# ScalarE's table sets loaded by hand in a perceiver layer: one set with Silu and Sin, one with Exp and Ln

## The chip, the cores and the metric

The kernel runs on the 8 cores of one Trainium2 chip. Every core runs the same program; two cores share one element of the batch and differ only in the half of the output columns that they make in the last stage. The time of a run is that of the slowest core, in microseconds (us) on the device; the time before is the median of 3 runs, 516.39 us (515.72 to 517.99).

## The reference

The input x has 4 batch elements of 128 tokens and 2048 features. Three blocks are added to it in turn, each on a layer norm of the running sum:

```
x = x + xattn(layernorm(x), ...)     # two sublayers over 512 x 4 channels
x = x + attn(layernorm(x), ...)      # 32 heads, 8 kv heads, weights as 4-bit codes with scales
x = x + ffn(layernorm(x), ...)       # 2048 x 2048, low-rank experts, top 2 of 16
```

Functions that ScalarE evaluates from a table stand in all three. The first block has a small attention, whose rotary embedding takes a sine and a cosine and whose softmax takes exponentials, and then a gated MLP over a context, `silu(gate) * up`. Each of these two sublayers writes its result back through the same formula:

```
delta = softplus(delta_low @ du_w.T + du_b);  A_neg = -softplus(A_logit)
A_bar = exp(delta * A_neg);  B_bar = (A_bar - 1) / (A_neg - eps) * B_proj
new = hs * [A_bar, 1] + out * [B_bar, delta * B_skip]
```

A softplus is computed as max(x, 0) + ln(1 + exp(-|x|)), so one write-back takes Abs, Exp, Ln and, for the decays A_bar, Exp again. The second block has a softmax, the third a softmax over 16 experts.

## The kernel before, in words

The program has four stages, each a function: `xattn_attention`, `xattn_mlp`, `grouped_query_attention` and `routed_ffn`. Within a stage every engine runs its own list of instructions, written out by hand in the order in which it issues them, and waits on semaphores. A stage ends in a barrier of all engines (L142), so the last engine to finish sets the start of the next stage.

Weights come as one stream of tiles of 128 x 512. SP loads two tiles at a time into a ring of 24 slots (`Weights.load`) and waits, before it refills a slot, until the tiles in it were used; a stage's list already loads tiles of the next stage. In all stages but the quantized attention a float32 tile is split into two parts: ScalarE rounds the high part (`high`, L221), VectorE or GpSimd subtracts it to get the low part (`low`, L230), and TensorE makes three matmuls with them (`product`, L245 to L247). There are 8 slots for parts, so `high` of a tile waits until the product eight tiles back is done. GpSimd takes every third tile and the first few of a stage. ScalarE also copies banks of PSUM and evaluates all functions.

ScalarE's functions are read from a table that has to be loaded ahead of them. In the kernel before, no line asks for a load; the compiler places one wherever the next function isn't in the set that is loaded. In the profile such a load has the line of the instruction behind it. Behind the first one there are none ahead of a Copy, an Identity or an Abs.

The places that the change touches, all in ScalarE's lists:

- `xattn_attention`, L755: nine DMA issues (the identity, positions, small tables), then copies of the turned input (L345), the high parts of the first eight tiles, the affine step of the read (L403, L412), the Sin for the rotary tables (L772), eight further high parts, copies of Q, K and V, the exponentials of the softmax (L783), and the write-back.
- The write-back, class `Write`: `scalar` (L476 to L489) makes the two softplus logarithms, one short (128 x 48, for A) and one long (128 x 512, for delta). VectorE's list `vector` begins at L507 with the short one, takes the long one at L514, makes three arguments (L518), for which ScalarE's `decays` makes three Exp (L494), and then goes on alone to the end of the stage.
- `xattn_mlp`, L993: four blocks of four gate and four up tiles. `silus(n)` (L1008) follows the twelfth high part counted from the block's start, VectorE's `units(n)` (L969) multiplies the result by up, and TensorE turns the product (L1050) between the next block's gate and up products, in the last block behind the side products. Later in the list `write.scalar` stands ahead of the last three high parts, and `write.decays` behind them.
- `grouped_query_attention`, L1559: copies of the turned input, then a long list of scaled copies.
- `routed_ffn`, L1987: the high part of the router weights (L1988), five high parts, the high parts of the turned input (L1993). VectorE makes the layer norm's scaling (L287, four times), the low part of the router (L1898) and of the input (L1902) for TensorE's first products (L2017, L2018).

Of the kernel before, what the change touches and what calls it, by code (L numbers as in the profile page):

```python
# [50 lines left out]
M_BLOCKS = M_HID // NT  # L51
# [26 lines left out]
KE = EXPERTS * RANK // P  # L78
F_BLOCKS = OWN // NT
F_TILES = F_BLOCKS * (KD + KE)  # L80


def f32(ap):
# [488 lines left out]
def xattn_attention(nc, env, t):  # L572
# [15 lines left out]
    with ExitStack() as ctx:  # L588
# [65 lines left out]
        @block.sync  # L654
        def _(sp):
            for c in range(4):
                cols = slice(c * NT, (c + 1) * NT)
                sp.dma_start(R[:, cols], t["x"][:, cols]).then_inc(x_loaded[c], 16)
            sp.dma_start(read_w[:, :, :],
                         t["a_read"]).then_inc(read.w_loaded, 16)  # L660
            st.load(sp, "a")

            sp.wait_ge(prob_turned, 4)
            sp.dma_start(read_w[:, :, :], t["m_read"]).then_inc(env["m_read_loaded"], 16)
# [87 lines left out]

        @block.scalar
        def _(act):
            act.dma_start(ident[:, :], t["ident"]).then_inc(ident_loaded, 16)  # L755
            act.dma_start(posi[:, :], t["pos"]).then_inc(pos_loaded, 16)
            act.dma_start(inv[:, :], t["x_inv"]).then_inc(pos_loaded, 16)
            for dst, src in ((gamma[:, :], t["a_gamma"]), (beta[:, :], t["a_beta"]), (mask[:, :], t["causal"]),
                             (side_w[:, :], t["a_side"]), (side_bias[:, :], t["a_side_bias"]), (DU[:, :], t["a_du"])):
                act.dma_start(dst, src).then_inc(small_loaded, 16)  # L760
            read.copy_x(act, banks[0:4], 0)
            for n in range(4):
                st.high(act, "a", n)
            read.read_sums(act, banks[4:8], 0)
            for n in range(4, PART_SLOTS):
                st.high(act, "a", n)
            act.wait_ge(small_loaded, SMALL)
            for o in range(A_OUTS):
                read.affine(act, banks[o], o, True)
                read.high_part(act, o)  # L770
            act.wait_ge(table_steps, 12)
            act.activation(sc[:, 0:2, :], sc[:, 0:2, :], ACT.Sin).then_inc(sin_done, 1)  # L772
            for n in range(PART_SLOTS, A_TILES):
                st.high(act, "a", n)
            for n in range(2):
                act.wait_ge(qk_turned, n + 1)
                act.activation((QT, KT)[n][:, :, :], blocks4(banks[n][:, :]), ACT.Copy).then_inc(qk_copied, 1)
            st.wait_used(act, "a", OUT - 1)
            act.activation(V, banks[6][:, :], ACT.Copy).then_inc(v_read, 1)
            def exponents(r):  # L780
                act.wait_ge(max_done, r + 1)
                for h in range(4 * r, 4 * r + 4):
                    last = act.activation(S[:, h, :], S[:, h, :], ACT.Exp, bias=nmax[:, h:h + 1], accum_out=rsum[:, h:h + 1])  # L783
                last.then_inc(exp_done, 1)

            def copy_turned(r):
                act.wait_ge(prob_turned, r + 1)
                act.activation(PT[:, 4 * r:4 * r + 4, :], blocks4(banks[4 + r % 2][:, :]), ACT.Copy).then_inc(prob_copied, 1)

            exponents(0)  # L790
            exponents(1)
            for r in range(2, 4):
                copy_turned(r - 2)
                exponents(r)
            copy_turned(2)
            copy_turned(3)

            act.wait_ge(pv_done, 1)
            act.activation(OT[:, :], banks[7][:, :], ACT.Copy).then_inc(o_copied, 1)
            act.activation(OH[:, :, :], blocks4(banks[7][:, :]), ACT.Copy).then_inc(o_high, 1)  # L800
            act.wait_ge(side_product_done, 1)
            write.add_bias(act, banks[2][:, 0:P])
            write.scalar(act, banks[5])
            write.decays(act)
            st.wait_used(act, "a", A_TILES - 1)
            write.copy_out(act, banks[0])
# [76 lines left out]
def xattn_mlp(nc, env, t):  # L883
# [10 lines left out]
    with ExitStack() as ctx:  # L894
# [30 lines left out]
        @block.sync  # L925
        def _(sp):
            for dst, src in ((gamma[:, :], t["m_gamma"]), (beta[:, :], t["m_beta"]),
                             (side_bias[:, :], t["m_side_bias"]), (DU[:, :], t["m_du"])):
                sp.dma_start(dst, src).then_inc(small_loaded, 16)
            st.load(sp, "m")  # L930
# [59 lines left out]

        @block.scalar
        def _(act):
            read.copy_x(act, banks[0:4], 0)  # L993
            for n in range(4):
                st.high(act, "m", n)
            read.read_sums(act, banks[4:8], 0)
            for n in range(4, PART_SLOTS):
                st.high(act, "m", n)
            act.wait_ge(small_loaded, SMALL)
            for o in range(M_OUTS):  # L1000
                read.affine(act, banks[o], o, True)
                read.high_part(act, o)

            def silus(n):
                st.wait_used(act, "m", 8 * n + 3)
                if n >= 2:
                    act.wait_ge(unit_done, n - 1)
                act.activation(gate[n % 2][:, :], gate_bank(n)[:, :], ACT.Silu).then_inc(silu_done, 1)  # L1008

            def unit_highs(n):  # L1010
                act.wait_ge(unit_turned, n + 1)
                act.activation(UH[:, 4 * n:4 * n + 4, :], blocks4(unit_bank(n)[:, :]), ACT.Copy).then_inc(unit_high, 1)

            for n in range(PART_SLOTS, M_TILES):
                st.high(act, "m", n)
                done = n - PART_SLOTS
                if done % 8 == 3 and done < WOD:
                    silus(done // 8)
                if done % 8 == 1 and 8 <= done < WOD:
                    unit_highs(done // 8 - 1)  # L1020
                if done == SIDE[EARLY - 1]:
                    unit_highs(M_BLOCKS - 1)
                if done == SIDE[-1]:
                    st.wait_used(act, "m", SIDE[-1])
                    write.add_bias(act, banks[6][:, 0:P])
                if done == SIDE[-1] + 1:
                    write.scalar(act, banks[5])
            write.decays(act)
            st.wait_used(act, "m", M_TILES - 1)
            write.copy_out(act, banks[7])  # L1030
# [66 lines left out]
def grouped_query_attention(nc, env, t):  # L1097
# [22 lines left out]
    with ExitStack() as ctx:  # L1120
# [435 lines left out]

        @block.scalar
        def _(act):
            for c in range(4):  # L1559
                act.wait_ge(x_turned, c + 1)  # L1560
                act.activation(XH[:, 4 * c:4 * c + 4, :], blocks4(x_banks[c][:, :]), ACT.Copy, scale=CODE_SCALE)\
                   .then_inc(x_high, 1)
# [253 lines left out]
def routed_ffn(nc, env, t, out):  # L1816
# [9 lines left out]
    with ExitStack() as ctx:  # L1826
# [61 lines left out]
        def _(pool):  # L1888
            norm.pool(pool)
            for n in range(F_TILES):  # L1890
                st.low(pool, "f", n)

        @block.vector
        def _(dve):
# [72 lines left out]

            for n in range(F_TILES):
                st.low(dve, "f", n)
# [14 lines left out]

        @block.scalar
        def _(act):
            act.wait_ge(env["router_loaded"], 16)  # L1987
            act.activation(AH[:, :, :], A[:, :, :], ACT.Copy).then_inc(a_high, 1)  # L1988
            for n in range(EARLY):
                st.high(act, "f", n)  # L1990
            for c in range(4):
                act.wait_ge(x_turned, c + 1)
                act.activation(XH[:, 4 * c:4 * c + 4, :], blocks4(banks[c][:, :]), ACT.Copy).then_inc(x_high, 1)  # L1993

            def rows_high_part(g):
                act.wait_ge(rows_turned, g + 1)
                act.activation(EH[:, 4 * g:4 * g + 4, :], blocks4(banks[g][:, :]), ACT.Copy).then_inc(rows_high, 1)

            for n in range(EARLY, F_TILES):
                st.high(act, "f", n)  # L2000
                if n == ROUTE_AT + 1:

                    act.wait_ge(steps, MAX_STEP)
                    act.activation(pr[:, :], res[:, RANK:AR], ACT.Exp, bias=nmax, accum_out=total).then_inc(exp_done, 1)
                if n - PART_SLOTS in (ROWS_AT, ROWS_AT + 1):
                    rows_high_part(n - PART_SLOTS - ROWS_AT)

        @block.tensor
        def _(pe):
# [18 lines left out]

            for n in range(F_TILES):
                if n == ROWS_AT:  # L2030
# [16 lines left out]
def perceiver_layer(nc, t, out):  # L2047
    streams = {"a": (t["a_stream"], A_TILES, False), "m": (t["m_stream"], M_TILES, False),
               "g": (t["g_stream"], G_TILES, True), "f": (t["f_stream"], F_TILES, False)}
    with ExitStack() as ctx:  # L2050
# [162 lines left out]
```

## Time and profile before

| | before |
|---|---|
| median of the timed runs | 516.39 us |
| profiled execution, span of the slowest core | 516.4 us |
| spans of the other cores | 505.9 to 514.2 us |
| TensorE busy | 415.7 us |
| VectorE busy | 422.7 us |
| ScalarE busy | 302.5 us |
| GpSimd busy | 311.8 us |
| bytes moved by DMA, mean rate | 122.26 MB, 237 GB/s |

The span is the time from the first to the last instruction of the slowest core in the profiled execution; it is the only time that the profile gives of this execution, and it stands beside the median of the timed runs. Busy times count the instructions of an engine; a busy TensorE is not TensorE at its peak. On the slowest core the stages begin, by the first instructions behind their barriers, at 0, 94.0, 185.9 and 455.8 us.

### The profile page before, as it was taken

The numbers are of one execution on the slowest core, as the hardware profiler recorded it, in microseconds if no ns is written. First come the engines' busy times: TensorE is split into PE (matmuls) and PEld (weight loads), VectorE is DVE, ScalarE is ACT, GpSimd is POOL, SyncE is SP. The second block draws the span as 40 slices with busy tenths as digits, with TensorE's granted clock in tenths as the row PEclk, the third lists the DMA queues.
The fourth block names the chain that finished last, engine by engine and source line by source line (L and its number), as shares of the span: only waits on it lengthen the run. The fifth ranks groups of instructions, "written<-read, shape, count | busy, mean of one in ns | idle before, by whom it ended". The sixth has DMA issues, their size and how long they took to land. (4 is left out here: it accounts for less than half of the span.)

```text
span 516.4 us, 11314 instructions; the slowest of 8 cores (505.9 to 516.4 us)
## 1 busy us (share of the span) xinstructions
PE 415.7 (81%) x3969; PEld 363.5 (70%) x3969; DVE 422.7 (82%) x999; ACT 302.5 (59%) x896; POOL 311.8 (60%) x260
## 2 busy tenths in 40 slices
PE   2859891777899258997989989788989999759786
PEld 2838681755688258887978878777887887648574
DVE  2877639457855986789999999999999999876996
ACT  0445651447656114766666677677787886454761
POOL 0353006564432515887877887877797899743752
PEclk9969897789887667887668799999999999978989
DMA  7999920157864048999979999989999999990001
GB/s 178 341 343 309 325 87 0 23 154 232 278 218 159 0 106 283 284 342 339 302 269 305 331 316 308 326 284 304 328 321 337 341 312 329 349 329 37 1 0 43
DMA packets 37725, 122.26 MB, mean 237 GB/s; under 512 B 7442, under 2 KB 7954, under 8 KB 37412
## 3 DMA queue, kind: packets, MB, share of 16 engines
q1 hardware_dynamic: 34434, 120.45, 71.7%
q10 hardware_dynamic: 3234, 1.09, 1.0%
q8 instruction: 32, 0.52, 0.5%
q14 instruction: 25, 0.20, 0.2%
HBM read 120.99 MB, written 0.52 MB: 235 GB/s over the span
## 5 line engine op out<-in xcount | busy, mean ns | idle before, releaser
L1704 PE MATMUL g_bank<-g_low_XH,ring 128*128 128x128 f16 x768 | 107.5, 239 | 13.7 <-DVE g_low_acc L1427 12.9
L230 POOL TENSOR_TENSOR WL<-ring,WH 128x512 fp32r<-128x512 f32 x54 | 75.1, 1404 | 68.4 <-ACT WH L221 68.3
L1427 DVE SCALAR_TENSOR_TENSOR g_low_acc<-g_bank,g_low_ST,g_low_acc 128x128 f32<-128x128 f32 x380 | 102.2, 339 | 9.4 <-PE g_bank L1705 7.7
L1705 PE MATMUL g_bank<-g_low_XL,ring 128*128 128x128 f16 x768 | 107.6, 240 | 0.0
L1704 PEld LDWEIGHTS g_bank<-g_low_XH,ring 128*128 128x128 fp8e4 x768 | 82.7, 108 | 19.7 <-issue 16.2
L1705 PEld LDWEIGHTS g_bank<-g_low_XL,ring 128*128 128x128 fp8e4 x768 | 83.4, 109 | 1.5 <-issue 1.3
L221 ACT ACTIVATE WH<-ring 128x512 fp32r<-128x512 f32 x116 | 68.1, 626 | 24.9 <-PE f_bank L247 14.1
L230 DVE TENSOR_TENSOR WL<-ring,WH 128x512 fp32r<-128x512 f32 x62 | 58.2, 968 | 26.4 <-ACT WH L221 26.1
L1378 POOL TENSOR_TENSOR g_low_acc<-g_low_acc,g_z 128x512 f32<-128x512 f32 (+1 forms) x54 | 67.8, 1255 | 13.9 <-ACT g_z L1602 7.0
L1704 PE MATMUL g_bank<-g_CH,ring 128*128 128x128 f16 x512 | 62.1, 219 | 6.4 <-DVE g_low_acc L1427 2.0
L1427 DVE SCALAR_TENSOR_TENSOR g_acc_o<-g_bank,g_low_STO,g_acc_o 128x128 f32<-128x128 f32 x248 | 66.3, 342 | 0.1
L1705 PE MATMUL g_bank<-g_low_CL,ring 128*128 128x128 f16 x512 | 61.9, 219 | 0.6 <-issue 0.6
L1602 ACT ACTIVATE g_z<-g_bank,g_low_ST 128x128 f32<-128x128 f32 x176 | 50.1, 402 | 16.5 <-PE g_bank L1705 16.3
L1378 POOL TENSOR_TENSOR g_low_acc<-g_low_acc,g_low_z 128x512 f32<-128x512 f32 (+1 forms) x40 | 51.7, 1293 | 12.9 <-ACT g_low_z L1602 6.9
L1704 PEld LDWEIGHTS g_bank<-g_CH,ring 128*128 128x128 fp8e4 x512 | 49.6, 98 | 13.9 <-issue 10.2
L1705 PEld LDWEIGHTS g_bank<-g_low_CL,ring 128*128 128x128 fp8e4 x512 | 50.0, 98 | 2.3 <-issue 2.1
L1378 POOL TENSOR_TENSOR g_acc_o<-g_acc_o,g_z 128x512 f32<-128x512 f32 x34 | 44.3, 1309 | 8.0 <-ACT g_z L1602 3.2
L1602 ACT ACTIVATE g_low_z<-g_bank,g_low_ST 128x128 f32<-128x128 f32 x132 | 37.6, 396 | 16.5 <-PE g_bank L1705 16.4
L1602 ACT ACTIVATE g_z<-g_bank,g_low_STO 128x128 f32<-128x128 f32 x128 | 35.9, 418 | 10.4 <-PE g_bank L1705 10.4
L1378 POOL TENSOR_TENSOR g_acc_o<-g_acc_o,g_low_z 128x512 f32<-128x512 f32 x26 | 33.8, 1305 | 4.2 <-ACT g_low_z L1602 1.7
L1602 ACT ACTIVATE g_low_z<-g_bank,g_low_STO 128x128 f32<-128x128 f32 x92 | 26.1, 415 | 6.8 <-PE g_bank L1705 6.8
L301 PE MATMUL a_bank<-identity 128*128 128x128 f32 x168 | 23.7, 297 | 5.7 <-DMA identity<-in_ident 5.7
(345 smaller groups left out, 908.9 us busy)
## 6 DMA issues: line engine op xcount, KB each, us to landing
ring<-in_g_stream SPq DMA_DIRECT2D x160, 512.0 KB, 7.5
ring<-in_m_stream SPq DMA_DIRECT2D x26, 512.0 KB, 19.2
ring<-in_f_stream SPq DMA_DIRECT2D x24, 512.0 KB, 18.6
ring<-in_a_stream SPq DMA_DIRECT2D x8, 512.0 KB, 15.4
residual<-in_x SPq DMA_DIRECT2D x4, 256.0 KB, 5.3
early<-in_a_read SPq DMA_DIRECT2D x1, 1024.0 KB, 12.3
early<-in_m_read SPq DMA_DIRECT2D x1, 1024.0 KB, 6.0
early<-in_g_scale_rows SPq DMA_DIRECT2D x1, 768.0 KB, 6.5
```

The lines of the kernel that those rows point to most:

```text
L221: eng.activation(self.WH[n % PART_SLOTS][:, :], self.tile(name, t), ACT.Copy).then_inc(self.hi_done, 1)
L230: eng.tensor_tensor(self.WL[n % PART_SLOTS][:, :], self.tile(name, t), f32(self.WH[n % PART_SLOTS][:, :]), ALU.subtract).then_inc(self.lo_ ...
L301: eng.matmul(bank[:, 0:P], ident[:, :], ident[:, :], start=True, stop=True)
L1378: pool.tensor_tensor(dst, dst, src, ALU.add).then_inc(z_added, 1)
L1427: dve.scalar_tensor_tensor(out=dst, in0=src, scalar=scale, in1=dst, op0=ALU.mult, op1=ALU.add)\
L1602: last = act.activation(dst, bank[:, (2 * e + j) * P:(2 * e + j + 1) * P], ACT.Copy, scale=scale)
L1704: pe.matmul(y, codes[:, c], high, start=True, stop=False)
L1705: mm = pe.matmul(y, codes[:, c], low, start=False, stop=True)
```

## The change

Six lines are added. Each loads, by hand, a named set: `WAVES` holds Silu and Sin, `POWERS` holds Exp and Ln.

```diff
+WAVES, POWERS = "silu_and_others", "natural_log_exp_and_others"
...
 # xattn_attention, scalar
+            act.preload_act_table_set(WAVES)
             act.dma_start(ident[:, :], t["ident"]).then_inc(ident_loaded, 16)
...
             act.activation(sc[:, 0:2, :], sc[:, 0:2, :], ACT.Sin).then_inc(sin_done, 1)
+            act.preload_act_table_set(POWERS)
             for n in range(PART_SLOTS, A_TILES):
                 st.high(act, "a", n)
...
 # xattn_mlp, scalar
+            act.preload_act_table_set(WAVES)
             read.copy_x(act, banks[0:4], 0)
...
                 if done % 8 == 3 and done < WOD:
                     silus(done // 8)
+                    if done // 8 == M_BLOCKS - 1:
+                        act.preload_act_table_set(POWERS)
...
 # grouped_query_attention, scalar
+            act.preload_act_table_set(POWERS)
             for c in range(4):
                 act.wait_ge(x_turned, c + 1)
...
 # routed_ffn, scalar
+            act.preload_act_table_set(POWERS)
             act.wait_ge(env["router_loaded"], 16)
             act.activation(AH[:, :, :], A[:, :, :], ACT.Copy).then_inc(a_high, 1)
```

## Rows read from the trace of the kernel before

**Rows 1.** The page: span, then busy us, share and instructions of each engine.
```profile
span 516.4 us, 11314 instructions; the slowest of 8 cores (505.9 to 516.4 us)
...
PE 415.7 (81%) x3969; PEld 363.5 (70%) x3969; DVE 422.7 (82%) x999; ACT 302.5 (59%) x896; POOL 311.8 (60%) x260
```

**Rows 2.** The page: the chain that ended last, by engine.
```profile
DVE 7%; PE 4%; ACT 0%; issue 0%; POOL 0%; DVEq 0%
```

**Rows 3.** Windows, core 0 then 2: PE, PEld, DVE, ACT, POOL busy; clock, DMA, GB/s.
```profile
200.00:300.00 100.00, 91.90 (x1092) 86.10 (x1090) 89.62 (x273) 65.10 (x231) 81.67 (x69) 0.75 0.96 311
...
200.00:300.00 100.00, 83.93 (x1174) 76.96 (x1171) 97.05 (x293) 71.67 (x257) 88.34 (x74) 0.95 1.00 328
```

**Rows 4.** Groups of ScalarE: line, operation, count | busy us, mean ns | idle before.
```profile
L487 ACT ACT_TABLE_LOAD x2 | 2.6, 1283 | 0.0
```

**Rows 5.** Timeline, first write-back: start, us, engine, line, what [idle before <-releaser].
```profile
71.97 0.63 ACT L485 ACTIVATE a_delta_log<-a_delta_log 128x512 f32<-128x512 f32 x1
72.62 1.28 ACT L487 ACT_TABLE_LOAD   x1
...
74.26 0.21 DVE L507 SCALAR_TENSOR_TENSOR a_decay<-a_side,a_decay_log 128x48 f32<-128x48 f32 x1 [3.68 <-ACT a_decay_log L487]
...
77.09 0.63 ACT L494 ACTIVATE a_G<-a_G 128x512 f32<-128x512 f32 x1 [1.11 <-DVE a_G L518]
```

**Rows 6.** Timeline, first block of the MLP, around Silu.
```profile
115.31 1.28 ACT L1008 ACT_TABLE_LOAD   x1
...
117.10 3.22 ACT L221 ACTIVATE WH<-ring 128x512 fp32r<-128x512 f32 x6
...
119.32 1.44 DVE L230 TENSOR_TENSOR WL<-ring,WH 128x512 fp32r<-128x512 f32 x1 [0.26 <-ACT WH L221]
...
121.41 0.66 PE L1050 MATMUL m_bank<-identity,m_unit 128*128 128x128 f32 x4 [1.34 <-DVE m_unit L969]
```

**Rows 7.** Timeline, last block of the MLP: the unit and its turn.
```profile
144.53 0.68 DVE L969 TENSOR_TENSOR m_unit<-m_bank,m_gate 128x512 f32<-128x512 f32 x1
...
147.34 0.72 PE L1050 MATMUL m_bank<-identity,m_unit 128*128 128x128 f32 x4
```

**Rows 8.** Timeline, second write-back.
```profile
158.81 0.43 PE L247 MATMUL m_bank<-WH,m_UL 128*128 128x512 f32 x1
...
160.37 1.66 ACT L221 ACTIVATE WH<-ring 128x512 fp32r<-128x512 f32 x3
...
161.58 1.29 POOL L230 TENSOR_TENSOR WL<-ring,WH 128x512 fp32r<-128x512 f32 x1 [6.78 <-ACT WH L221]
...
162.05 1.36 DVE L230 TENSOR_TENSOR WL<-ring,WH 128x512 fp32r<-128x512 f32 x1 [0.35 <-ACT WH L221]
...
163.34 0.19 DVE L507 SCALAR_TENSOR_TENSOR m_decay<-m_side,m_decay_log 128x48 f32<-128x48 f32 x1
```

**Rows 9.** Timeline, start of the kernel: VectorE's four scalings, ScalarE's first copy.
```profile
12.80 1.91 DVE L287 TENSOR_SCALAR hidden<-residual,a_ln_mv,a_ln_rstd 128x512 f32<-128x512 f32 x4 [1.08 <-POOL a_ln_rstd L271]
...
14.55 0.60 ACT L345 ACTIVATE a_XT<-a_bank 128x512 f32<-128x512 f32 x1 [4.87 <-PE a_bank L294]
```

**Rows 10.** Timeline of ScalarE: its first instructions in the MLP and the quantized attention.
```profile
95.20 0.60 ACT L345 ACTIVATE m_XT<-m_bank 128x512 f32<-128x512 f32 x1 [13.02 <-PE m_bank L294]
...
191.16 2.17 ACT L1561 ACTIVATE g_low_XH<-g_bank 128x512 f16<-128x512 f32 x4 [19.91 <-PE g_bank L294]
```

**Rows 11.** Timeline, start of the routed layer.
```profile
455.82 1.27 ACT L1988 ACTIVATE f_AB<-early 128x1280 fp32r<-128x1280 f32 x1 [10.89 <-PEq L142]
...
457.19 4.87 DVE L287 TENSOR_SCALAR hidden<-residual,f_ln_mv,f_ln_rstd 128x512 f32<-128x512 f32 x4 [1.09 <-POOL f_ln_rstd L271]
457.69 4.09 POOL L230 TENSOR_TENSOR WL<-ring,WH 128x512 fp32r<-128x512 f32 x3 [0.61 <-ACT WH L221]
...
461.99 1.48 DVE L1898 TENSOR_TENSOR f_AB<-early,f_AB 128x1280 fp32r<-128x1280 f32 x1
...
464.21 0.47 PE L2017 MATMUL f_bank<-f_AB,f_XH 128*128 128x160 f32 x1 [1.04 <-DVE f_XL L1902]
```

## The prediction

> **What bounds the kernel now.** I read the first part of the page, the granted clock by stretch, the chain of waits, the groups of ScalarE's instructions, and then the order of time around each table load. The page shows a kernel with no single bound: TensorE and VectorE are each busy for some 81 %, ScalarE for 59 % [rows 1]. The chain of waits gives only VectorE and TensorE and next to nothing to ScalarE [rows 2], but it reaches back no further than the last stage, since each stage ends at a barrier. So what a ScalarE instruction is worth has to be read stage by stage. The slowest core is one whose TensorE was held at a lower granted clock for part of the quantized attention: 0.75 from 200 to 300 us, where core 2 had 0.95, and it issued 1092 matmuls there against 1174 [rows 3].
>
> There are nine table loads on seven lines, all of one length, 1283 ns [rows 4]: one ahead of the first copy, one each for Sin and for the softmax's Exp, Ln and Exp in the first write-back, Silu, and Exp, Ln and Exp in the second write-back. The change makes them six. Whether a load costs time depends on what ScalarE would have done in its place.
>
> **Loads that go, with nothing behind them.** The softmax load and the Exp loads ahead of both rows of decays go, and give nothing: behind the first of these decay loads ScalarE still sat idle 1.11 us until VectorE had an argument [rows 5], and the other two stand before waits of the same kind. Cost or gain: 0.
>
> **First write-back.** Here VectorE waited 3.68 us for the short Ln and began its chain at 74.26. The Exp ahead began at 71.97 and took 0.63, so it ended at 72.60; the load began at 72.62 and took 1.28 [rows 5]. Without it the Ln follows the Exp directly. Consecutive ScalarE instructions overlap: six of 626 ns took 3.22 us, a pitch of 0.52, so about 0.1 is saved in each junction [rows 6]. Gain: 1.28 + 0.02 + 0.1 = 1.4 us. VectorE runs from there to the end of the stage, and TensorE and GpSimd are done well before it, so the barrier moves by the same 1.4. Bounds: 1.3 (no overlap) and 1.4.
>
> The Trainium skill (ScalarE: Activation LUTs, What ACT_TABLE_LOAD costs) says that a switch costs the load of 1283 ns and a drain of about 1380 ns, some 2.66 us together. Rows 5 show the 1283 ns, but no such drain: the load starts 0.02 us after the Exp's end, and its end at 73.90 plus a short Ln already leads to VectorE's start at 74.26. What the page's figure would give is the fourth rival below.
>
> **Silu.** The load at 115.31 held Silu and the six high parts behind it, which ran without idle time from 117.10. Their low parts were late for it: VectorE's at 119.32 took 1.44 and only then came the product of gate and up that TensorE waited for, 1.34 us, before it turned the unit at 121.41 [rows 6]. Without the load the high parts start about 1.4 earlier: each waits for its slot, which the product eight tiles back frees, and they were not held by that, since they ran without a gap. The wait of TensorE closes, and no more can be won than it was: 1.3 us. The blocks after it follow from this turn, so they shift as a whole. Bounds: 0 (if the parts turn out to wait for their slots) and 1.4.
>
> In the last block the new load for Exp and Ln stands right behind Silu and delays four high parts by 1.28. They are needed late: VectorE's product there was made at 144.53, and TensorE, which had side products to do, turned it at 147.34 without idle time [rows 7]. With 0.68 for the product itself the slack is 147.34 - 145.21 = 2.1 us, so 1.28 is covered. If that cover were gone the cost would be 1.28.
>
> **Second write-back.** Two loads (Exp, Ln) stood ahead of the last three high parts, which ran from 160.37 to 162.03; the third began at about 161.40. Without the loads ScalarE could be there 2 x 1.28 + 2 x 0.1 = 2.8 us earlier, but the parts also wait for their slots: the last one for a product whose last matmul began at 158.81 and took 0.43, 159.24 [rows 8]. The next to last can start one product (three matmuls of 0.26) before, about 158.45, and ends at 159.1. GpSimd's low part then runs 159.1 to 160.4 instead of 161.58 to 162.87. VectorE's last low part ended 0.54 after GpSimd's (162.05 + 1.36 = 163.41 against 162.87), as these two delay each other, so it ends at about 160.95, and the chain that began at 163.34 begins at 160.9. Gain: 2.4 us. From there VectorE again runs to the end of the stage. Bounds: 1.3 (if slots come later by about what one load took) and 2.8.
>
> **Loads that are added or moved.** At the start the load now stands ahead of nine DMA issues on ScalarE's queue, and pushes them back by up to 1.28. ScalarE's own first work comes after 4.87 us of idle time [rows 9], so its later end is covered; the identity comes later to matmuls that only keep TensorE warm. What remains is how these small transfers then meet the activations that SP loads. Bounds: 1.3 either way, taken at 0. The load after Sin takes the place of the one before it in the same queue: 0. At the start of the MLP the load takes 1.28 from the barrier on, while the first copy was due 1.2 us after it, after a wait of 13.02 [rows 10]: under 0.1, and TensorE still has turns to do then. In the quantized attention the idle time is 19.91 [rows 10]: 0.
>
> The last one is in the routed layer, and here it touches the chain that ends the kernel. ScalarE's rounding of the router began at 455.82, at the barrier, and the high parts behind it let GpSimd start its low parts at 457.69; these took 4.09 us, and VectorE's four scalings beside them 4.87 [rows 11], where the same four alone took 1.91 [rows 9]. With the load, GpSimd starts 1.28 later, 458.97, and the scalings are done by about 459.1; the router's high part is ready at 458.4, in time. But then VectorE's subtraction of the router (1.48 alone, at 461.99) runs beside GpSimd. If it is stretched as the scalings were, by 4.87/1.91 or 2.55, it ends at 459.1 + 3.8 = 462.9, against 463.47; if only by half, at 461.3, before ScalarE's first part of the input. TensorE's first product came at 464.21. Gain 0.6, as the scalings are the nearest row; bounds: a gain of 1.4, and a loss of 1.3 if a part by ScalarE ends last instead.
>
> **The sum.** -1.4 - 1.3 - 2.4 - 0.6 = -5.7 us. The profiled execution has a span of 516.4, and the median of the timed runs is 516.39, so nothing has to be carried over: 516.4 - 5.7 = 510.7 us. The quantized attention that follows lets the shift through whatever bounds it, as its stream of weights is released by its own products.
>
> **The rivals.**
> First, both MLP terms go into waits for TensorE, which frees the slots: the high parts then wait for slots instead of loads. Left are 1.4 + 0.6: 514.4. For it speaks that the last parts are already near their slots [rows 8]; against it that TensorE itself waited for VectorE [rows 6].
>
> Second, slower: the granted clock. The low stretch on core 0 cost it (1174 - 1092)/1092 of 100 us, 7.5 us [rows 3]. If, with shorter gaps, such a stretch lasts as long again, while TensorE sets the pace, the time is 510.7 + 7.5 = 518.2. It decides from 5.7/7.5, some 76 us more of it. Nothing in the trace ties the stretch to ScalarE. In the reverse, the stretch falling away, core 0 alone would end at 510.7 - 7.5 = 503.2, and the others, none of which was over 10.5 us ahead [rows 1], would set the end: I take 507, halfway.
>
> Third, in the routed layer the load costs 1.3 instead of gaining 0.6: 512.6. For it speaks that ScalarE starts this stage without slack; against it, that VectorE is late by its conflict with GpSimd.
>
> Fourth, each of the four loads on the path (Ln, Silu, Exp, Ln) also holds back what follows it by as much again as its own length, in a place that the busy rows don't show: 4 x 1.28 = 5.1, and 510.7 - 5.1 = 505.6. Rows 5 speak against it, with 0.02 us ahead of a load and a short Ln right behind. The drain that the Trainium skill (the same page and section) names would be such a place; by its figure, 4 x 1.38, it would be 505.2.
>
> Fifth, the change doesn't do what it says: automatic loads stay beside the new ones. Then the added ones are covered and it is 516.4.
>
> **How the numbers follow.** Chances: forecast 0.60, first rival 0.10, second 0.06 slower and 0.10 for its reverse, third 0.08, fourth 0.03, fifth 0.03. The range 507 to 515 holds the forecast with its bounds (the start and the routed layer are 1.3 each), the first and third rivals and the reverse of the second; outside are the slow clock, the fourth and the fifth and a tail, under 0.2. About 0.5 %, 2.6 us, is what a measurement can tell from no change. Faster by more: forecast, third, fourth and the reverse, less a tail of 0.01: 0.80. Within: first, fifth, and tails, 0.15. Slower: 0.05.
>
> **What would show it.** Right: six loads of 1283 ns in the profile after; VectorE's idle time ahead of the first write-back's chain falls from 3.68 to about 2.3; TensorE's wait of 1.34 at its first turn of a unit is gone, and its last turn still has no idle time ahead of it; the last high part of the MLP ends about 2 us nearer to the side's copy; the scalings of the last stage take about 2 us, not 4.87. It is wrong if the load behind Silu shows up as idle time of TensorE, if the last high parts wait for matmuls as long as they waited for loads, or if the first product of the last stage comes more than 8.4 us after its barrier.

## The result, and the profile after

The changed kernel takes 508.89 us (median of 4 runs, 507.35 to 510.17) against 516.39: a ratio of 0.984, 95 % interval 0.980 to 0.988. Ratios here and below go by the fast runs of both kernels and not by the two medians, whose quotient is 0.985 here. The time is 7.5 us less where 5.7 were forecast, and inside the range of 507 to 515. That the sum came out near is in part luck: by the table below, the routed layer gave 3.2 us more than forecast (1.3 up to its first product, 1.9 behind it) and the second write-back 0.4 more, while the first write-back and the stretches of the MLP gave 1.9 less. The slowest core of the profiled execution is now core 1, with a span of 508.1 us. Its page, which answers to [rows 1] and [rows 2]:

```profile
span 508.1 us, 11311 instructions; the slowest of 8 cores (498.8 to 508.1 us)
...
PE 415.6 (82%) x3969; PEld 366.2 (72%) x3969; DVE 424.0 (83%) x999; ACT 298.2 (59%) x893; POOL 313.5 (62%) x260
...
DVE 6%; PE 3%; ACT 1%; issue 1%; ACTq 0%
```

Three instructions are gone, three loads, and ScalarE is busy for 4.3 us less (3 x 1.283 = 3.85, and some spread). The gain is in the work of other engines that came sooner, or ran at a higher clock, as the table below shows by stretch. The groups of loads (line, count, busy us, mean ns, idle time before) answer to [rows 4]:

```profile
L759 ACT ACT_TABLE_LOAD x1 | 1.3, 1283 | 0.7 <-PEq L2215 0.7
...
L778 ACT ACT_TABLE_LOAD x1 | 1.3, 1283 | 0.0
...
L999 ACT ACT_TABLE_LOAD x1 | 1.3, 1283 | 11.9 <-PEq L146 11.9
...
L1027 ACT ACT_TABLE_LOAD x1 | 1.3, 1283 | 0.0
...
L1568 ACT ACT_TABLE_LOAD x1 | 1.3, 1283 | 14.7 <-PEq L146 14.7
...
L1997 ACT ACT_TABLE_LOAD x1 | 1.3, 1283 | 10.9 <-PEq L146 10.9
```

Six, as written. The last two ask for the set that is already loaded, and still take 1283 ns each.

**Where the time went.** The stages have marks that every core passes (a first chain, a barrier, a first product), so the stretches between marks can be read from the timelines and taken as a mean over the eight cores. r1 is the changed kernel profiled a second time; it is the first experiment.

| stretch, us | before | after | r1 | forecast |
|---|---|---|---|---|
| first scalings to first write-back's chain | 61.57 | 60.79 | 60.45 | -1.4 |
| MLP: barrier to first product | 16.13 | 16.99 | 16.58 | 0 |
| first product to first unit (Silu) | 10.77 | 9.70 | 9.78 | -1.3 |
| third unit to the side's bias (last block) | 15.47 | 15.70 | 15.85 | 0 |
| the side's bias to second write-back's chain | 9.97 | 7.16 | 7.15 | -2.4 |
| quantized attention, barrier to barrier | 265.83 | 265.83 | 266.04 | 0 |
| routed layer: barrier to first product | 8.41 | 6.52 | 6.52 | -0.6 |
| first product to the softmax's Exp | 14.43 | 12.51 | 12.22 | 0 |

All others agree within 0.2, the start aside: the first scalings come at 11.92, 12.30 and 12.12, with 9.9 to 14.0 on single cores. The differences of before and after add up to -7.4.

First write-back, the timeline of core 1, for [rows 5]. The short Ln (L491) stands directly behind the long Exp, and VectorE waits 2.47 instead of 3.68:

```profile
72.81 0.63 ACT L489 ACTIVATE a_delta_log<-a_delta_log 128x512 f32<-128x512 f32 x1
...
73.35 0.23 ACT L491 ACTIVATE a_decay_log<-a_decay_log 128x48 f32<-128x48 f32 x1
...
73.68 0.21 DVE L511 SCALAR_TENSOR_TENSOR a_decay<-a_side,a_decay_log 128x48 f32<-128x48 f32 x1 [2.47 <-ACT a_decay_log L491]
```

First block of the MLP, core 1, for [rows 6]. Silu comes without a load. The high parts now do wait, 0.21, for slots, but the unit is there before TensorE wants it (at 123.77, no idle time; at most 0.11 us on the other cores, where it was 1.31 to 1.34 before):

```profile
118.22 0.58 ACT L1015 ACTIVATE m_gate<-m_bank 128x512 f32<-128x512 f32 x1
...
120.10 1.36 ACT L225 ACTIVATE WH<-ring 128x512 fp32r<-128x512 f32 x2 [0.21 <-PE m_bank L251]
...
123.77 0.70 PE L1059 MATMUL m_bank<-identity,m_unit 128*128 128x128 f32 x4
```

Second write-back, core 1, for [rows 8]. The last high part ends at 161.14, 6.52 behind the side's bias, against 8.67 before. It waits 0.58 for its slot, but VectorE's low part behind it takes 0.69 and not 1.36: GpSimd's began 1.16 ahead of it and is nearly done (160.01 to 161.29), where in [rows 8] it began only 0.47 ahead:

```profile
154.62 0.35 ACT L472 ACTIVATE m_sideT<-m_bank,m_side_bias 128x128 f32<-128x128 f32 x1
...
160.01 1.28 POOL L234 TENSOR_TENSOR WL<-ring,WH 128x512 fp32r<-128x512 f32 x1 [3.95 <-ACT WH L225]
...
160.51 0.63 ACT L225 ACTIVATE WH<-ring 128x512 fp32r<-128x512 f32 x1 [0.58 <-PE m_bank L251]
...
161.17 0.69 DVE L234 TENSOR_TENSOR WL<-ring,WH 128x512 fp32r<-128x512 f32 x1 [1.04 <-ACT WH L225]
...
161.78 0.20 DVE L511 SCALAR_TENSOR_TENSOR m_decay<-m_side,m_decay_log 128x48 f32<-128x48 f32 x1
```

Start of the routed layer, core 1, for [rows 11]:

```profile
450.92 1.28 ACT L1997 ACT_TABLE_LOAD   x1 [10.95 <-PEq L146]
...
452.31 1.92 DVE L291 TENSOR_SCALAR hidden<-residual,f_ln_mv,f_ln_rstd 128x512 f32<-128x512 f32 x4 [1.09 <-POOL f_ln_rstd L275]
...
454.08 8.56 POOL L234 TENSOR_TENSOR WL<-ring,WH 128x512 fp32r<-128x512 f32 x5 [1.89 <-ACT WH L225]
454.14 1.49 DVE L1908 TENSOR_TENSOR f_AB<-early,f_AB 128x1280 fp32r<-128x1280 f32 x1
...
456.60 2.48 DVE L1912 TENSOR_TENSOR f_XL<-f_bank,f_XH 128x512 fp32r<-128x512 f32 x4 [0.98 <-ACT f_XH L2004]
...
457.44 0.31 PE L2028 MATMUL f_bank<-f_AB,f_XH 128*128 128x160 f32 x1 [1.68 <-DVE f_XL L1912]
```

The load holds ScalarE's parts back, so GpSimd begins when VectorE's four scalings are nearly done: they take 1.92 and not 4.87. The router's subtraction then runs beside GpSimd and takes its 1.49 all the same. It is GpSimd that pays, with 8.56 / 5 = 1.71 for a low part that takes 1.28 in the second write-back above. VectorE even waits 0.98 for ScalarE, the price of the load, and the first product still comes 1.9 earlier. The Trainium skill (SBUF — State Buffer, Who interferes with whom) has VectorE and GpSimd exclude each other at a shared pair of ports, where the issue order, not the operation, decides which of the two is blocked. The rows agree that one engine can pay alone, and that the operation by itself does not say which: VectorE's low part of [rows 8] has two operands like the router's subtraction, began 0.47 behind GpSimd's, and took 1.36 where it takes 0.69 above. That the order decides here is not shown; the two begin 0.06 apart, too close to read which was first.

### The profile page after: what moved, and what is told of

The parts are those of the page before. It is cut to its first block and busy times, and to the rows that moved or that the text cites. A ratio compares the mean times of both kernels' runs of the same rounds, so it can differ in the third digit from the quotient of the medians.

```text
span 508.1 us, 11311 instructions; the slowest of 8 cores (498.8 to 508.1 us)
## 1 busy us (share of the span) xinstructions
PE 415.6 (82%) x3969; PEld 366.2 (72%) x3969; DVE 424.0 (83%) x999; ACT 298.2 (59%) x893; POOL 313.5 (62%) x260
## 5 line engine op out<-in xcount | busy, mean ns | idle before, releaser
L1714 PE MATMUL g_bank<-g_low_XH,ring 128*128 128x128 f16 x768 | 99.7, 229 | 17.8 <-DVE g_low_acc L1436 17.1
L1715 PE MATMUL g_bank<-g_low_XL,ring 128*128 128x128 f16 x768 | 99.7, 229 | 0.0
L1714 PEld LDWEIGHTS g_bank<-g_low_XH,ring 128*128 128x128 fp8e4 x768 | 78.7, 103 | 23.9 <-issue 20.2
L1715 PEld LDWEIGHTS g_bank<-g_low_XL,ring 128*128 128x128 fp8e4 x768 | 79.2, 103 | 1.5 <-issue 1.3
L234 DVE TENSOR_TENSOR WL<-ring,WH 128x512 fp32r<-128x512 f32 x62 | 60.2, 1007 | 17.9 <-ACT WH L225 17.8
L1715 PE MATMUL g_bank<-g_low_CL,ring 128*128 128x128 f16 x512 | 63.1, 222 | 0.9 <-issue 0.9
L305 PE MATMUL a_bank<-identity 128*128 128x128 f32 x168 | 26.6, 321 | 4.8 <-DMA identity<-in_ident 4.8
```

The source lines that it names most:

```text
L234: eng.tensor_tensor(self.WL[n % PART_SLOTS][:, :], self.tile(name, t), f32(self.WH[n % PART_SLOTS][:, :]), ALU.subtract).then_inc(self.lo_ ...
L305: eng.matmul(bank[:, 0:P], ident[:, :], ident[:, :], start=True, stop=True)
L1714: pe.matmul(y, codes[:, c], high, start=True, stop=False)
L1715: mm = pe.matmul(y, codes[:, c], low, start=False, stop=True)
```

## The experiments

They ran in two groups, each on one chip and beside the kernel before: 518.73 us in the first group (r1 to r4), 517.25 in the second (r5 to r7). Ratios are against that kernel, with 95 % intervals. Where r5 to r7 are set beside r1 or r3, the two ran in different groups, so their medians are compared across chips.

**r1, the changed kernel again.**

> The changed kernel once more, so that stretches can be compared in a second profile. If its gain is made by the table loads: a time of 507 to 511 us, the same six loads, the first chain of the second write-back beginning 7.15 us after the side's copy by ScalarE on every core (9.97 before), and the last stage's first product 6.5 us after its barrier (8.4 before). If a good part of it was a luckier granted clock: 511 us or more, with the same stretches inside the stages.

509.08 us (506.85 to 511.51), ratio 0.983 (0.977 to 0.989). It gives the column r1 of the stretches, which tells what repeats: the second write-back and the routed layer to 0.01, while the first write-back and the start of the MLP move with the clock.

**r2, the load of the routed layer taken out.** POWERS is loaded already, so this load changes nothing that is computed.

```diff
 # routed_ffn, scalar
-            act.preload_act_table_set(POWERS)
             act.wait_ge(env["router_loaded"], 16)
```

> The load at the start of the routed layer is left out (the set is loaded already). Theory: this load works as a delay; it holds GpSimd's low parts back until VectorE's four scalings are done. Without it the scalings take 4.9 us again instead of 1.9, the first product comes 8.4 us after the barrier instead of 6.5, and the time goes up by 2 to 4 us. Rival: a load is only a cost, and the stage was shorter by a higher granted clock; then the first product comes as early as with the load, or up to 1.3 us earlier, and the time is the same or 1 us lower.

512.37 us (511.43 to 515.2), ratio 0.989 (0.982 to 0.995): 3.3 over r1. The first product is back at 8.41 behind the barrier on every core. A load that loads nothing new saves time, as a delay for another engine. But 1.9 of the 3.3 are in this stretch, and 1.7 in the next (13.93 against 12.22). That one is decided by the granted clock. Windows from the first product to the softmax's Exp (stretch; then its length, TensorE busy, weight loads, VectorE, ScalarE, GpSimd, each with its count; granted clock, DMA share, GB/s): before on core 5,

```profile
454.84:470.55 15.71, 15.71 (x67) 13.59 (x68) 9.28 (x15) 6.45 (x12) 5.65 (x5) 0.72 0.15 33
```

after on core 1,

```profile
457.44:469.67 12.23, 12.23 (x69) 10.62 (x70) 11.89 (x15) 7.63 (x15) 9.42 (x7) 1.00 0.43 129
```

and without the load on core 2:

```profile
451.08:466.84 15.76, 15.76 (x67) 13.64 (x68) 9.27 (x15) 6.44 (x12) 5.63 (x5) 0.71 0.22 47
```

TensorE is busy throughout in all three, so its clock sets the length. On all 32 cores of before, after, r1 and r2 the stretch is 12.2 at a granted clock of 1.00 (the whole of it at 2.4 GHz) and 13.1 to 15.8 at 0.71 to 0.87 (part of it at 1.2 GHz). With the load 14 of 16 cores have 1.00, without it none of 16. In the four other profiles that keep this load (r3, r5, r6, r7) it is 29 of 32. Ahead of this stretch TensorE turned the scaled input: with the load sixteen squares in one run, without it in pieces, as here on core 5 of before, where it waits for the stretched scalings:

```profile
448.93 1.71 PE L294 MATMUL f_bank<-identity,hidden 128*128 128x128 f32 x8
...
451.34 0.66 PE L294 MATMUL f_bank<-identity,hidden 128*128 128x128 f32 x4 [0.69 <-DVE hidden L287]
...
452.75 0.66 PE L294 MATMUL f_bank<-identity,hidden 128*128 128x128 f32 x4 [0.75 <-DVE hidden L287]
```

That these pieces are why the clock then falls fits the rows, and is not shown. With the load, too, what TensorE did just before goes with the clock: on the five of the 48 cores that fell to 0.87 it stood idle for 2.50 us ahead of the first product, and on the 43 that kept 1.00 for 1.2 to 1.8.

**r3, the load behind the last Silu moved** to directly ahead of the second write-back.

```diff
                     if done % 8 == 3 and done < WOD:
                         silus(done // 8)
-                    if done // 8 == M_BLOCKS - 1:
-                        act.preload_act_table_set(POWERS)
...
+                    act.preload_act_table_set(POWERS)
                     write.scalar(...)
```

> The load of Exp and Ln behind the last Silu stands instead right ahead of the second write-back's functions, where ScalarE waited 1.21 us for the side. Theory: behind Silu it was not covered; TensorE waited about 1.0 us for the last unit. Then the stretch from the third unit to the side's bias on ScalarE falls from 16.04 to 15.1 us or less, and the time by about 1 us. Rival (as predicted): it was covered by 2.1 us of slack; then the stretch stays, and the time is the same or up to 0.2 us longer.

504.9 us (504.1 to 506.65), ratio 0.975 (0.970 to 0.981): 4.2 under r1, where about 1 was expected. The last block takes 13.53 on all eight cores instead of 15.85 in the mean. So the load was not covered where the prediction said so. After, core 3, for [rows 7]:

```profile
139.51 0.39 PE L250 MATMUL m_bank<-WL,m_YH 128*128 128x512 f32 x1
...
139.54 1.28 ACT L1027 ACT_TABLE_LOAD   x1
...
144.41 0.68 DVE L975 TENSOR_TENSOR m_unit<-m_bank,m_gate 128x512 f32<-128x512 f32 x1
...
145.14 0.95 PE L1059 MATMUL m_bank<-identity,m_unit 128*128 128x128 f32 x4 [1.04 <-DVE m_unit L975]
...
146.31 0.63 PE L250 MATMUL m_bank<-WL,m_UH 128*128 128x512 f32 x1
```

With the load moved, core 3:

```profile
143.43 0.68 DVE L975 TENSOR_TENSOR m_unit<-m_bank,m_gate 128x512 f32<-128x512 f32 x1
...
144.19 0.63 PE L1058 MATMUL m_bank<-identity,m_unit 128*128 128x128 f32 x4
...
144.89 0.40 PE L250 MATMUL m_bank<-WL,m_UH 128*128 128x512 f32 x1
...
150.69 1.28 ACT L1034 ACT_TABLE_LOAD   x1
...
151.99 0.24 ACT L483 ACTIVATE m_decay_log<-m_side 128x48 f32<-128x48 f32 x1
```

After, TensorE waits 1.04 for the unit, and its matmuls of 128 x 512 then take 0.63 each and not 0.40: the granted clock fell to 1.2 GHz behind the wait. Without the wait they stay at 0.40 on all eight cores of r3. The wait alone does not bring the fall: core 4 of after has it too, 1.05, and stays at 0.40. The windows from the third unit to the side's bias part the two prices. First before, core 3:

```profile
136.06:151.17 15.11, 14.29 (x83) 12.28 (x83) 10.33 (x15) 9.88 (x17) 5.13 (x4) 0.89 0.90 251
```

after, cores 3 and 4,

```profile
135.97:152.01 16.04, 14.26 (x83) 12.45 (x83) 10.60 (x15) 10.93 (x18) 5.40 (x4) 0.89 0.81 259
...
135.51:150.28 14.77, 12.90 (x83) 11.13 (x83) 10.71 (x15) 10.94 (x19) 5.39 (x4) 1.00 0.83 267
```

and with the load moved, core 3:

```profile
136.23:149.77 13.54, 12.72 (x83) 11.08 (x83) 11.51 (x15) 9.55 (x18) 5.42 (x4) 1.00 0.91 278
```

At the full clock the load costs 14.77 - 13.54 = 1.23; that most cores fall to 0.89 costs 16.04 - 14.77 = 1.27 more. The two explain 2.3 of the 4.2 us in the mean; the mean span of the eight cores falls by 2.6 (503.2 to 500.6), and the rest is not in any stretch of the table and within the scatter of the slowest core.

**r4, GpSimd waits for the scalings instead.** If delay is all that the load gives, a wait gives it without 1.28 of ScalarE.

```diff
 # routed_ffn, gpsimd
             norm.pool(...)
+            pool.wait_ge(norm.scaled, 4)
...
 # routed_ffn, scalar
-            act.preload_act_table_set(POWERS)
```

> The load at the start of the routed layer is left out, and GpSimd waits for the four scalings before its first low part. Theory (the conflict of VectorE's scalings with GpSimd is what the load avoided, by chance): scalings 1.9 us, and since ScalarE is 1.3 us earlier with the input's high parts, the first product comes 5.3 to 5.6 us after the barrier; the time is about 1 us under the changed kernel's. Rival (the load's delay had nothing to do with it): as without the load, first product 8.4 us after the barrier or no difference between the three kernels.

512.25 us (509.95 to 512.89), ratio 0.988 (0.983 to 0.994): no better than r2, and 3.2 over r1 where 1 under it was expected. The scalings take 1.92, as with the load, so it was GpSimd's early start that stretched them. The first product comes 5.45 behind the barrier, as expected, and the next stretch takes 16.66. Core 0:

```profile
449.39 10.33 POOL L234 TENSOR_TENSOR WL<-ring,WH 128x512 fp32r<-128x512 f32 x5 [2.11 <-ACT WH L225]
...
453.02 3.08 DVE L234 TENSOR_TENSOR WL<-ring,WH 128x512 fp32r<-128x512 f32 x5
...
457.29 0.50 PE L249 MATMUL f_bank<-WH,f_XH 128*128 128x512 f32 x1 [2.79 <-POOL WL L234]
```

VectorE has nothing to wait for now and goes straight on to its own low parts, at 0.62 each; GpSimd's take 10.33 / 5 = 2.07 beside them, and TensorE, which comes a microsecond sooner, waits 2.79 for one of GpSimd's low parts. Behind that wait the granted clock falls on seven of eight cores (0.80 to 0.90 over the stretch, 16.3 to 17.5 us long). The one that keeps 1.00 takes 14.67, still 2.45 more than r1. The gain turned into a new wait for the engine that was made to wait.

**r5, r3 with the load at the MLP's start moved too,** to the end of the attention's list, and the one of the quantized attention left out.

```diff
 # xattn_attention, scalar, behind write.copy_out
+            act.preload_act_table_set(WAVES)
 # xattn_mlp, scalar
-            act.preload_act_table_set(WAVES)
 # grouped_query_attention, scalar
-            act.preload_act_table_set(POWERS)
```

> All loads that are left stand where ScalarE is idle: as with the load moved ahead of the second write-back's functions, and beside it the load of Silu and Sin stands at the end of the first sublayer's list instead of at the start of the MLP, and the load in the quantized attention is left out; the one in the routed layer stays. Theory: the stretch from the MLP's barrier to its first product, 16.1 to 17.0 us on most cores, falls by up to 0.3 us to the 15.9 that it was before; the time is 504 to 506 us, 0 to 0.5 under the kernel with that one load moved. Rival (the longer stretch is the granted clock's, not the load's): 16.4 on the mean again, no difference.

504.79 us (503.28 to 506.81), ratio 0.976 (0.971 to 0.981): the same as r3. The MLP's barrier to first product takes 16.54 with or without the load (r1 and r3 16.58), so the load there costs nothing, as the rival of this run had it. What made that stretch long in the profiled execution of after were cores 0 and 1: 17.6 and 19.5 us at granted clocks of 0.72 and 0.61, where the others had 0.80 to 0.90 and 16.1 to 16.8.

**r6, the load ahead of the short Ln put back,** in both write-backs.

```diff
 # Write.scalar
+        eng.preload_act_table_set(POWERS)
         # ahead of the short Ln
```

> The changed kernel with a load put back ahead of the short Ln of both write-backs. Theory: each costs its 1.28 and an overlap of 0.1, so VectorE's idle time ahead of the first chain goes up by 1.4, and the stretch from the side's bias to the second chain from 7.15 to 8.55; the time goes up by about 2.8 us. Rival (the second write-back's gain came from the other load, or from TensorE's clock): the second stretch stays at 7.2 to 7.5 and the time goes up by 1.4.

512.22 us (509.53 to 513.4), ratio 0.989 (0.983 to 0.995): 3.1 over r1. The first chain comes 1.40 later, the second 1.42 (8.57 against 7.15). That is one load and the overlap of 0.1 that it breaks, as in the prediction. The drain that the Trainium skill adds to a switch (ScalarE: Activation LUTs, What ACT_TABLE_LOAD costs) would make it about 2.7 for each; no stretch here shows it. These loads do not switch the set, though, while those of before did, and there [rows 5] left no room for it either. With the load back in the first write-back, six of the eight cores also take 15.9 to 16.3 from the MLP's barrier to its first product again, as seven did in before (the other two 19.5); without it (r1, r5, r7) it is 16.1 to 17.0. So the slower start of the MLP comes with the shorter write-back and a lower clock there (0.80 to 0.90 against 0.89 to 0.91), and not with the load at the start.

**r7, the load ahead of the first Silu put back.**

```diff
                     if done % 8 == 3 and done < WOD:
+                        if done < 8:
+                            act.preload_act_table_set(WAVES)
                         silus(done // 8)
```

> The changed kernel with a load put back ahead of the first Silu. Theory: the stretch from the MLP's first product to the first unit goes up by 1.1 to 1.4 from 9.4 (where the clock is high) to the 10.66 of before, TensorE waits about 1.3 us again at its first turn of a unit, and the time goes up by about 1.2 us. Rival: later waits for the slots take it up, and the time stays.

510.29 us (507.59 to 511.24), ratio 0.985 (0.979 to 0.991), 1.2 over r1, which these runs do not tell from nothing. The stretches do: the first unit comes 1.28 later, and TensorE's wait at its turn is back, core 2:

```profile
115.59 1.28 ACT L1026 ACT_TABLE_LOAD   x1
...
121.68 0.65 PE L1061 MATMUL m_bank<-identity,m_unit 128*128 128x128 f32 x4 [1.33 <-DVE m_unit L975]
```

But the last block takes 15.10 on all eight cores, as on most cores of before (15.12), 0.75 less than r1, though it still has its own load. With this first load there, the low clock falls ahead of the last turn and not behind it, and TensorE has no idle time at that turn. Core 3:

```profile
138.22 0.63 PE L250 MATMUL m_bank<-WL,m_YH 128*128 128x512 f32 x1
...
146.28 0.62 PE L1061 MATMUL m_bank<-identity,m_unit 128*128 128x128 f32 x4
...
146.98 0.39 PE L250 MATMUL m_bank<-WL,m_UH 128*128 128x512 f32 x1
```

So of 1.28 only some 0.5 remain, and with Silu's load in place the load behind the last Silu is covered.

## Why the prediction was right, and where it was wrong

**First write-back, -1.4: right.** r6 put 1.40 back. The mean of after shows less (0.78) because the clock moves this stretch too; on cores with an equal 0.92 from the softmax's Exp on, it went from 21.4 to 21.8 down to 20.2 to 20.4, and VectorE's wait from 3.68 to 2.47 (2.3 forecast).

**Silu, -1.3: right in its stretch** (1.07 in after, 1.28 in r7), and with it the step that TensorE's wait bounds it. That "the blocks after it follow from this turn, so they shift as a whole" failed: r7 shows that the last block gives 0.75 of it back.

**The load behind the last Silu, 0: wrong.** The step that failed is "the slack is 147.34 - 145.21 = 2.1 us, so 1.28 is covered". The slack was real in [rows 7], but it came from TensorE's clock, and another term of the same sum took it away: r7 shows the load covered (15.10 against 15.12 without it in before) as long as Silu's load stands. In before TensorE went into that block at 1.2 GHz, here on core 3, and so was late at the turn:

```profile
137.81 0.63 PE L246 MATMUL m_bank<-WL,m_YH 128*128 128x512 f32 x1
...
145.60 0.62 PE L1050 MATMUL m_bank<-identity,m_unit 128*128 128x128 f32 x4
```

After, the same matmul of the same core took 0.39, TensorE was at the turn early and waited there. The prediction named this sign (the load shows up as idle time of TensorE) but gave it no chance of its own. Its 1.28 for a lost cover was the right size for the load alone, 1.23; the fall of the clock behind the wait doubled it on most cores. That the table has this stretch nearly unchanged (15.47 and 15.70) is luck: the load takes what TensorE at the full clock would have given, down to 13.53 (r3). Why the clock is low ahead of this block in one version and not in the other stays open. All have a wait of 2.1 to 2.3 at the turn before it on most cores; r7 shows that Silu's load alone brings the low clock back on all eight cores, but three cores of r6 have it without that load.

**Second write-back, -2.4: right in mechanism, 2.82 measured.** The step that was off is when GpSimd's low part begins: forecast at 159.1 - 153.36 = 5.74 behind the side's bias (which began at 153.36 in before), and measured at 160.01 - 154.62 = 5.39, as the next to last high part found its slot free sooner. The rest held: the last high part ended 6.52 behind the bias (159.24 + 0.63 - 153.36 = 6.51 forecast), and VectorE's low part 0.57 behind GpSimd's (0.54 forecast).

**The start, 0, and the loads that were given nothing: right,** but not by the step named for it. The load was to push nine DMA issues back by up to 1.28. On core 1 of after the first is issued while the load runs, 0.03 behind its start; on core 0 of before it was issued at 0.73:

```profile
0.72 1.28 ACT L759 ACT_TABLE_LOAD   x1 [0.72 <-PEq L2215]
0.75 0.40 ACTq L760 DMA_DIRECT2D identity<-in_ident  x1
```

So that cost, and the width that it gave the range, was not there. The load at the MLP's start was right at 0 (r5), though the stretch itself grew with the shorter write-back (r6), and so was the quantized attention: its stretch is the same 265.83 to 0.01, so neither of the second rival's two ways (a longer or a shorter low stretch there) took place. In the single profile the long stretch merely stands on other cores.

**The routed layer, -0.6: mis-sized; it is -1.9, and -1.9 more in the stretch behind it.** That the load frees the scalings was right, to 0.1 us. The step that failed is "if it is stretched as the scalings were". The router's subtraction, of two operands, was not stretched at all beside GpSimd (1.49 against 1.48 alone); a one-operand scaling was the nearest row by place and not by kind. The nearest by kind would not have told it either, as the low part of [rows 8] was stretched (1.36 for 0.69); why the subtraction was not stays open. The bound was wrong as well: a gain of 1.4 was to be the most, the first product gained 1.9. And the sum ended at the first product, though the clock of the next 12 us changed with the load as well. r2 gives both together: 3.3 us of time.

**What the sum hid.** The routed layer gave 3.8 where 0.6 were forecast; the last block and the clock at the MLP's start took about 1.1 that were not. With the load out of the last block the kernel takes 504.8 to 504.9 (r5, r3), 2.4 % under the kernel before and the best version here.

## What to carry to other kernels

A table load is worth its own length and the overlap of 0.1 us that it breaks, where the next function in the queue is what another engine waits for; where to put one that remains is worth as much as taking one out, and directly ahead of a wait of ScalarE's own was free. A slack that is read from one trace has to be read with TensorE's clock: slack that a slow TensorE made is gone when it runs fast. Before a barrier's first instructions are reordered, look at which engines they pit against each other; the load that loaded nothing was worth 3.3 us here, about half because it kept GpSimd out of VectorE's way and half by the clock behind it, and a plain wait in its place lost that again.

## What the runs showed of the hardware

- A load of a set that is already loaded takes the same 1283 ns.
- A DMA issue on ScalarE's queue does not wait for the table load ahead of it (0.75 us, with the load from 0.72 to 2.00).
- VectorE and GpSimd do not slow each other evenly. Beside GpSimd, four one-operand scalings took 4.87 instead of 1.92; a two-operand subtraction kept its 1.49, while GpSimd's low parts went from 1.28 to 1.71 in after and 2.07 in r4; a two-operand low part of VectorE that began 0.47 behind GpSimd's took 1.36 instead of 0.69.
- Where TensorE is busy throughout, the granted clock settles the length of a stretch: from the first product to the softmax's Exp, 12.2 at 1.00 on every core, and 13.1 to 13.4, 14.6 to 14.7 and 15.7 to 15.8 at 0.87, 0.77 and 0.71 to 0.72, for the same work.
